# Reordering the DMA queue of a bidirectional state-space kernel: one store and four loads between two groups of copies

## The chip, the cores and the metric

One Trainium2 chip, one of its cores. The metric is the time of one execution on the device in microseconds (us). A profiled execution gives a trace of every instruction and every DMA; times inside it count from the start of its span.

## The reference

The input `x` is (8, 64, 128, 128) in float32: 8 images of 64 channels. Each row of an image (for the weights `row`) and each column (for `col`) is a sequence of 128 steps with 64 channels, and goes through a Mamba block in both directions:

```python
xz = seq @ in_w.T;  x, z = xz[..., :di], xz[..., di:]          # di = 128
x = silu(causal_conv(x, conv_w, conv_b))                        # 4 taps
dt, B, C = split(x @ xp_w.T)                                    # 4, 16 and 16 wide
delta = softplus(dt @ dt_w.T + dt_b);  A = -exp(A_log)
h = exp(delta * A) * h + (delta * x) * B                        # 16 states a channel, over time
y = sum over the states of (h * C) + x * D
out = (y * silu(z)) @ out_w.T
```

The two directions are averaged, rows and columns are averaged, and then each image is normalised over 4 groups of channels, goes through silu and gets `x` added. A second layer takes a 3x3 mean, a 64x64 product over the channels and a residual sum.

## The kernel before, in words

The work is cut into **tiles** of 4 sequences of 128 steps, so 512 positions. An image has 64 tiles: `i` = 0 to 31 are rows, 32 to 63 are columns. With 8 images that makes 512 tiles, numbered `n`. After the 64 tiles of an image comes a stage for the normalisation and the second layer (from line 399 on in the queue's program). Each of the five engines has a program of its own, written out by hand; semaphores join them. Every body function is called once per tile (`phases`, line 252, folds the middle of an image into loops), and a step of tile `n` also prepares tile `n + 1` (called `m` in places).

In a tile both directions (`d` = 0 and 1) are worked on. The 128 channels times 16 states fill 16 **units** of 128 partitions by 1024 elements: units 0 to 7 are direction 0, units 8 to 15 direction 1 (`unit_parts`, line 28). A unit goes through four engines:

- TensorE (`product`, line 469, matmuls at L482): 64 small matmuls give (delta * x) * B into one of two PSUM buffers `pb`. It waits until the scan two units before is done.
- VectorE (`scan`, line 852, L860): the recurrence along the time, into one of eight hidden buffers `hid` in the big tile `big`.
- GpSimd (`mulc`, line 1060, L1066): multiplies the hidden states by C, held in `Cb`, in place. Unit 0 of a tile first waits for `c_loaded[0]`, unit 8 for `c_loaded[1]`.
- TensorE again (`state_sum`, line 488, L495): sums the states of four units into `py`, in two halves. The first sum of a tile waits for four units of GpSimd and stands behind the product of unit 6; the product of unit 7 comes behind it.

ScalarE computes the decays, exp(delta * A), 16 activations a direction (`exps`, line 659, L664). It needs delta spread in another layout, `delta4`: quarter `h` of the channels is copied to four groups of partitions. In steps 0 to 7 of a tile it makes direction 1 of this tile, in steps 8 to 15 direction 0 of the next. Between them lie the next tile's softplus (`read_dpre`, L697 and L698, each waiting for a TensorE product, then `softplus`, L704, L707, L710) and other reads of PSUM. VectorE completes the softplus: after unit 4 `correction` (L881, which waits for L710), after unit 6 `log1p` (L885), after unit 7 `make_delta` (L889). These three read two tiles in SBUF each. The scans read one in SBUF and one in PSUM.

**The DMA queue.** All transfers of the kernel are issued by SyncE in one program (lines 277 to 422), one after the other; a wait in it holds back everything behind it. For the change these helpers matter:

- `spread_delta(m, d)` (line 316, L319): 16 copies of 64 KB from `delta` to `delta4`, each counting on `delta4_loaded[d][h]`.
- `store_c(m, par)` (line 322, L325): waits until ScalarE has put the rows of C into `c_rows`, and stores them to DRAM, two DMAs.
- `load_c(m, par, d)` (line 327, L331): waits until these stores have landed, and loads C back, spread over the partitions: four DMAs of 256 KB for one direction.
- `store_out` (line 343, L346): one store of a tile's output.
- `load_window` (line 309, L314), `load_turn` and `store_turn` (lines 334 and 338): input for a later tile, and the transposing of the image.

`body` (line 366) gives the order in a tile: once GpSimd is done with the tile before, C for direction 1 of this tile; a turn load in the first half of an image; then, when delta of the next tile is made, the spreading of direction 0, the store of the next C, the spreading of direction 1 (after ScalarE's last decay of direction 1 of this tile, which frees `delta4`), the store of the output of the tile before, C for direction 0 of the next tile (once eight units of GpSimd in this tile are done, which frees that half of `Cb`), and the window load.

Of the kernel before, what the change touches and what calls it, by code (L numbers as in the profile page):

```python
# [32 lines left out]
def build(nc, x, inT, convT, xpT, xpdt, dtT, alog, chan, outT, gn, mixT, eye, sel, statesum, groupmean, out):  # L33
# [21 lines left out]
    with ExitStack() as ctx:  # L55
# [6 lines left out]
        def sem(name):  # L62
            return ctx.enter_context(nc.semaphore(name))
# [78 lines left out]
        exp_done = sem("exp_done")  # L142
# [135 lines left out]
        def _(sp):  # L278
# [30 lines left out]
            def load_window(b, i, o, par):  # L309
                source = (x, xT)[o][bass.ds(b, 1)].rearrange("a c r w -> (a c) r w")  # L310
                rows = source[:, bass.ds((i - TILES * o) * SEQS, SEQS), :]
                for upper in range(2):
                    at = TAPS - 1 - upper
                    sp.dma_start(xw[C * upper:C * upper + C, par, :, at:at + L], rows).then_inc(window_loaded[par], 16)  # L314

            def spread_delta(m, d):
                for h in range(SLICES):
                    for c in range(SLICES):
                        sp.dma_start(delta4[32 * c:32 * c + 32, d, h, :],  # L319
                                     delta[32 * h:32 * h + 32, d, :]).then_inc(delta4_loaded[d][h], 16)  # L320

            def store_c(m, par):
                sp.wait_ge(c_read, m + 1)
                for d in range(2):
                    sp.dma_start(c_all[par, d], c_rows[32 * d:32 * d + STATES, :]).then_inc(c_stored, 16)  # L325

            def load_c(m, par, d):
                sp.wait_ge(c_stored, m * 32 + 32)
                for c in range(SLICES):
                    rows = c_all[par, d, 4 * c:4 * c + 4, :].rearrange("n t -> (n t)")  # L330
                    sp.dma_start(Cb[32 * c:32 * c + 32, d, :, :, :].rearrange("p n s t -> p (n s t)"),  # L331
                                 rows.partition_broadcast(32)).then_inc(c_loaded[d], 16)

            def load_turn(b, turn):
                pair = x[bass.ds(b, 1)].rearrange("a c h w -> h (a c) w")[:, bass.ds(2 * turn, 2), :]
                sp.dma_start(xin[:], pair).then_inc(xin_loaded, 16)

            def store_turn(b, turn):
                sp.wait_ge(xt_read, b * TURNS + turn + 1)
                pair = xT[bass.ds(b, 1)].rearrange("a c w h -> w (a c) h")[:, bass.ds(2 * turn, 2), :]  # L340
                sp.dma_start(pair, xout[:]).then_inc(xt_stored, 16)

            def store_out(b, i, o, m):
                sp.wait_ge(out_read, m + 1)
                rows = acc[bass.ds(b, 1), o].rearrange("a c r w -> (a c) r w")[:, bass.ds((i - TILES * o) * SEQS, SEQS), :]
                sp.dma_start(rows, ostage[:].rearrange("p (s t) -> p s t", s=SEQS)).then_inc(out_stored, 16)  # L346
# [19 lines left out]
            def body(b, t):  # L366
                n = t.n
                turn = FIRST_TURNS - 1 + t.i
                if not t.first:
                    sp.wait_ge(mulc_done, n * UNITS)  # L370
                load_c(n, t.par, 1)
                if t.turns:
                    sp.wait_ge(xt_ready, b * TURNS + turn)
                    load_turn(b, turn)
                if t.has1:
                    sp.wait_ge(delta_made, n + 2)
                    spread_delta(n + 1, 0)
                    sp.wait_ge(c_loaded[1], n * 64)
                    store_c(n + 1, 1 - t.par)
                    sp.wait_ge(exp_done, n * 32 + 32)  # L380
                    spread_delta(n + 1, 1)
                if not t.first:
                    store_out(b, t.i - 1, t.o_last, n - 1)
                if t.has1:
                    sp.wait_ge(mulc_done, n * UNITS + 8)
                    load_c(n + 1, 1 - t.par, 0)
                if t.has3:
                    if t.o3 == 1 and t.o2 == 0:
                        sp.wait_ge(xt_stored, (b + 1) * (TURNS * 16))
                    sp.wait_ge(z_ready, n + 2)  # L390
                    load_window(b, t.i + 3, t.o3, 1 - t.par)
                if t.turns:
                    store_turn(b, turn)
# [4 lines left out]
            for b in phases(sp, start, body, flush):  # L398
                end = b * PER_IMAGE + PER_IMAGE
                sp.wait_ge(out_stored, end * 16)  # L400
                sp.sem_inc(tiles_over)
                for h in range(2):
                    rows = acc[bass.ds(b, 1), 0].rearrange("a c r w -> (a c) r w")[:, HALF * h:HALF * h + HALF, :]
                    sp.dma_start(xrec[C * h:C * h + C, :].rearrange("p (r w) -> p r w", w=W), rows).then_inc(r_loaded, 16)
                    cols = acc[bass.ds(b, 1), 1].rearrange("a c w r -> (a c) w r")[:, :, HALF * h:HALF * h + HALF]
                    sp.dma_start(col_all[C * h:C * h + C, :, :], cols).then_inc(r_loaded, 16)
                image = x[bass.ds(b, 1)].rearrange("a c h w -> (a c) h w")
                for h in range(2):
                    sp.dma_start(g_all[C * h:C * h + C, 1:1 + HALF, 1:1 + W],
                                 image[:, HALF * h:HALF * h + HALF, :]).then_inc(g_loaded, 16)  # L410

                sp.wait_ge(g_done, b * 8 + 2)
                sp.dma_start(g_all[0:C, GR - 1, 1:1 + W], g_all[C:P, 1, 1:1 + W]).then_inc(halo_loaded, 16)
                sp.dma_start(g_all[C:P, 0, 1:1 + W], g_all[0:C, GR - 2, 1:1 + W]).then_inc(halo_loaded, 16)
                result = out[bass.ds(b, 1)].rearrange("a c h w -> (a c) (h w)")
                for c in range(4):
                    sp.wait_ge(final_done, b * 16 + 4 * c + 4)
                    for h in range(2):
                        sp.dma_start(result[:, h * PIX + c * (PIX // 4):h * PIX + (c + 1) * (PIX // 4)],
                                     xrec[C * h:C * h + C, c * (PIX // 4):(c + 1) * (PIX // 4)]  # L420
                                     ).then_inc(stored, 16)
# [730 lines left out]
```

## Time and profile before

| what | value |
|---|---|
| median of 3 runs | 29932.19 us (29924.79 to 29986.78) |
| the profiled execution | 30027.19 us |
| its span, first to last instruction | 30025.5 us |
| TensorE (PE) matmuls busy | 25729.3 us (86%) |
| VectorE (DVE) busy | 25675.9 us (86%) |
| GpSimd (POOL) busy | 22977.7 us (77%) |
| ScalarE (ACT) busy | 16769.4 us (56%) |
| mean granted TensorE clock | 0.810 |
| DMA | 2669.42 MB, mean 89 GB/s |

The busy times are unions over the whole span. In the rows below `PE` is a matmul, `PEld` a weight load, `SPq` the issue of a DMA by SyncE, and `Cb<-c_scratch` what is written and what is read. "Idle before" names what released the engine. "issue" is time in which the engine waited for nothing that the profile shows.

### The profile page before, as it was taken

Reading aid. Unit: us, or ns where it says so; the run is one execution under the profiler, and the core shown is the slowest. Engines: PE = TensorE matmul, PEld = TensorE weight load, DVE = VectorE, ACT = ScalarE, POOL = GpSimd, SP = SyncE. Lnnn points to the kernel's source line nnn. Section 1 sums busy time; section 2 is a strip of 40 time slices with the busy share of each in tenths; the row PEclk is TensorE's granted clock in tenths of the full one; section 3 lists DMA queues with packets and bytes.
Section 4 is the critical chain, followed back from the end, with each engine's and each line's share of the span. In section 5 each row is a group of like instructions: output and inputs, shape, how many; then the busy total and the mean of one; then the engine's idle time right before and its main releaser. Section 6 shows DMA issues by size and latency. Waiting matters only on the chain.

```text
span 30025.5 us, 1382893 instructions
## 1 busy us (share of the span) xinstructions
PE 25729.3 (86%) x615700; PEld 14220.5 (47%) x615700; DVE 25675.9 (86%) x14889; ACT 16769.4 (56%) x25555; POOL 22977.7 (77%) x9284
## 2 busy tenths in 40 slices
PE   7898788897899878888788987888878888788987
PEld 4444444454454444444444444444444444444454
DVE  7888888888888888888888898888888888888888
ACT  5555455555555545555455564555545565455554
POOL 6888768887688876888768886778867888678886
PEclk8888778887888878888788887888878888788887
DMA  3443433434344443444434444444343443444444
GB/s 81 92 90 87 90 88 89 90 88 89 88 90 90 90 87 88 91 90 89 87 89 93 90 89 87 91 89 91 87 85 89 93 91 88 85 91 91 90 89 86
DMA packets 1630662, 2669.42 MB, mean 89 GB/s; under 512 B 516736, under 2 KB 911504, under 8 KB 1485200
## 3 DMA queue, kind: packets, MB, share of 16 engines
q1 hardware_dynamic: 1625488, 2586.82, 39.4%
q8 instruction: 4909, 80.43, 1.2%
q14 instruction: 265, 2.17, 0.0%
HBM read 1343.26 MB, written 167.77 MB: 50 GB/s over the span
## 4 chain that ended last, share of the span: by engine, by line
PE 39%; issue 17%; DVE 15%; SPq 12%; ACT 6%; DMA 5%; POOL 4%; DVEq 0%; ACTq 0%; POOLq 0%
PE pb L482 16%; SPq L319 10%; PE py L495 9%; DVE big L860 7%; PE pre L444 5%; POOL big L1066 4%; DMA Cb<-c_scratch 3%; DVE Bm L899 2%; ACT big L664 2%; PE pre L436 2%; DMA delta<-delta 2%; DVE delta L889 2%; PE py L503 1%; PE pt L448 1%; PE pt L453 1%
## 5 line engine op out<-in xcount | busy, mean ns | idle before, releaser
L1066 POOL TENSOR_TENSOR big<-big,Cb 128x1024 f32<-128x1024 f32 x8192 | 21019.7, 2594 | 5421.0 <-DMA Cb<-c_scratch 3695.6
L860 DVE TENSOR_TENSOR_SCAN big<-big,pb 128x1024 f32<-128x1024 f32 x8192 | 18499.7, 2274 | 2638.3 <-PE pb L482 2571.4
L664 ACT ACTIVATE big<-delta,A_s 128x508 f32<-128x508 f32 x16384 | 10533.6, 706 | 4862.7 <-DMA delta<-delta 4760.0
L482 PE MATMUL pb<-Bm,duT 32*32 32x128 f32 x524288 | 11209.1, 307 | 2090.6 <-DVE big L860 1585.2
L482 PEld LDWEIGHTS pb<-Bm,duT 32*32 32x32 f32 x524288 | 8632.0, 116 | 7062.7 <-issue 7004.4
L495 PE MATMUL py<-big,sum_s 128*32 128x256 f32 x65536 | 5488.7, 461 | 456.0 <-POOL big L1066 428.4
L495 PEld LDWEIGHTS py<-big,sum_s 128*32 128x32 f32 x65536 | 1956.5, 125 | 3800.4 <-issue 2563.3
L436 PE MATMUL pre<-xw,conv_w 128*128 128x512 f32 x4096 | 2416.2, 674 | 108.8 <-DMA xw<-in_x_dram 94.2
L899 DVE TENSOR_TENSOR Bm<-pt,sum_s 128x2048 f32<-128x2048 f32 x1024 | 2316.0, 2262 | 84.7 <-PE pt L453 84.7
L732 ACT ACTIVATE ostage<-pre 64x512 f32<-64x512 f32 x512 | 303.2, 592 | 3421.5 <-PE pre L508 3421.5
L444 PE MATMUL pre<-u,dt_w 128*128 128x512 f32 x2048 | 1926.6, 1040 | 74.8 <-ACT delta L698 60.3
L697 ACT ACTIVATE tmp<-pre,chan_s 128x512 f32<-128x512 f32 x1024 | 700.6, 684 | 1860.7 <-PE pre L444 1858.4
L1072 POOL TENSOR_TENSOR u<-tmp 128x1024 f32<-128x1024 f32 x504 | 1195.9, 2373 | 653.0 <-ACT tmp L677 652.8
L503 PE MATMUL py<-u,D_w 128*128 128x512 f32 x2048 | 1423.8, 783 | 5.2 <-issue 5.2
L881 DVE SCALAR_TENSOR_TENSOR tmp<-tmp 128x1024 f32<-128x1024 f32 x512 | 1175.9, 2297 | 223.1 <-ACT tmp L710 220.9
L453 PEld LDWEIGHTS pt<-B_w,u 128*128 128x128 f32 x8192 | 1070.3, 201 | 618.7 <-ACT duT L715 368.6
L453 PE MATMUL pt<-B_w,u 128*128 128x16 f32 x8192 | 1122.5, 270 | 182.0 <-ACT duT L715 136.2
L448 PE MATMUL pt<-ident,du 128*128 128x128 f32 x4096 | 787.2, 323 | 333.1 <-ACT xout L727 306.3
L671 ACT ACTIVATE tmp<-tmp 128x1024 f32<-128x1024 f32 x504 | 530.5, 1053 | 864.5 <-DVE tmp L866 862.4
L436 PEld LDWEIGHTS pre<-xw,conv_w 128*128 128x128 f32 x4096 | 635.6, 194 | 675.2 <-issue 543.6
L877 DVE TENSOR_TENSOR zs<-py,zs 128x512 f32<-128x512 f32 x512 | 351.9, 687 | 618.5 <-PE py L495 618.5
L683 ACT ACTIVATE tmp<-tmp 128x512 f32<-128x512 f32 x512 | 323.1, 631 | 885.8 <-DVE tmp L872 885.8
(92 smaller groups left out, 14607.1 us busy)
## 6 DMA issues: line engine op xcount, KB each, us to landing
delta<-delta SPq DMA_DIRECT2D x16384, 64.0 KB, 2.0
Cb<-c_scratch SPq DMA_DIRECT2D x4096, 256.0 KB, 6.8
xw<-in_x_dram SPq DMA_DIRECT2D x512, 128.0 KB, 5.7
acc_scratch<-ostage SPq DMA_DIRECT2D x512, 128.0 KB, 2.4
xw<-xT_scratch SPq DMA_DIRECT2D x512, 128.0 KB, 5.8
big<-acc_scratch SPq DMA_DIRECT2D x32, 2048.0 KB, 26.8
xin<-in_x_dram SPq DMA_DIRECT2D x256, 128.0 KB, 6.7
xT_scratch<-xout SPq DMA_DIRECT2D x256, 128.0 KB, 5.7
```

What stands on the lines that cost most here:

```text
L319: sp.dma_start(delta4[32 * c:32 * c + 32, d, h, :], delta[32 * h:32 * h + 32, d, :]).then_inc(delta4_loaded[d][h], 16)
L436: mm = pe.matmul(pre[:, :], w, window(par, shift), start=(part == 0), stop=(part == 1))
L444: pe.matmul(pre[:, :], dt_w[:, o, :], u[:, par, direction, :], start=True, stop=True).then_inc(dpre_ready, 1)
L453: mm = pe.matmul(pt[:, k * STATES:(k + 1) * STATES], u[:, par, d, k * P:(k + 1) * P], B_w[:, o, :], start=True, stop=True)
L482: mm = pe.matmul(to[32 * c:32 * c + 32, :, STEP * k:STEP * k + STEP], duT[r:r + 32, d, k, 32 * h:32 * h + 32], Bm[r:r + 32, d, k, 4 * c:4 ...
L495: mm = pe.matmul(py[32 * h:32 * h + 32, 2 * sp * L:2 * sp * L + 2 * L], sum_s[:, :], v[:, :, L - 1::-1] if d else v, start=False, stop=(gr ...
L503: pe.matmul(py[:, :], D_w[:, o, :], v[:, :, ::-1, ::-1] if d else v, start=(d == 0), stop=False, skip_group_check=True)
L664: act.activation(decay[:, d, h, :, nh, 1:L], step, ACT.Exp, scale=A_s[:, o, h, nh:nh + 1]).then_inc(exp_done, 1)
L860: dve.tensor_tensor_scan(hid[:, unit % 8, :], a, pb[:, unit % 2].rearrange("p s t -> p (s t)"), 0.0, ALU.mult, ALU.add).then_inc(scan_done, 1)
L899: dve.tensor_tensor(Bm[:, d, :, :, :].rearrange("p k n t -> p (k n) t"), pt[:, 0:BLOCKS * STATES].unsqueeze(2).to_broadcast([P, BLOCKS * S ...
L1066: pool.tensor_tensor(v, v, Cb[:, d, :, 2 * sp:2 * sp + 2, :].rearrange("p n s t -> p s n t"), ALU.mult).then_inc(mulc_done, 1)
L1072: pool.tensor_tensor(u[:, par], v, sigmoid, ALU.mult).then_inc(u_ready, 1)
```

## The change

In `body` of SyncE's program the wait for the decays and the spreading of direction 1 move behind the store of the output and behind the loads of C for direction 0 of the next tile. The waits of these loads (for GpSimd's eighth unit, and inside `load_c` for the landing of the rows of C) now stand ahead of the spreading. Everything else is as before, the other engines' programs too.

```diff
--- before.py
+++ after.py
@@ -377,13 +377,13 @@
                     spread_delta(n + 1, 0)
                     sp.wait_ge(c_loaded[1], n * 64)
                     store_c(n + 1, 1 - t.par)
-                    sp.wait_ge(exp_done, n * 32 + 32)
-                    spread_delta(n + 1, 1)
                 if not t.first:
                     store_out(b, t.i - 1, t.o_last, n - 1)
                 if t.has1:
                     sp.wait_ge(mulc_done, n * UNITS + 8)
                     load_c(n + 1, 1 - t.par, 0)
+                    sp.wait_ge(exp_done, n * 32 + 32)
+                    spread_delta(n + 1, 1)
                 if t.has3:
                     if t.o3 == 1 and t.o2 == 0:
                         sp.wait_ge(xt_stored, (b + 1) * (TURNS * 16))
```

## Rows read from the trace of the kernel before

**Rows 1.** The page, the chain that ended last: shares of the span by engine.

```profile
PE 39%; issue 17%; DVE 15%; SPq 12%; ACT 6%; DMA 5%; POOL 4%; DVEq 0%; ACTq 0%; POOLq 0%
```

**Rows 2.** The list of waits: engine line waited for: us in total, times, longest us.

```profile
POOL big L1066 <- DMA Cb<-c_scratch: 3695.6, 484, 26.8
...
ACT tmp L697 <- PE pre L444: 1858.4, 767, 4.8
...
PE pb L482 <- issue: 452.6, 412, 5.0
...
PE py L495 <- POOL big L1066: 428.4, 288, 10.1
...
DVE tmp L881 <- ACT tmp L710: 220.9, 309, 1.5
```

**Rows 3.** The timeline of SP's issues at a boundary: start us, us, what.

```profile
1056.99 0.90 SPq L325 DMA_DIRECT2D c_scratch<-c_rows  x2
1057.94 12.31 SPq L319 DMA_DIRECT2D delta<-delta  x16
1070.52 0.56 SPq L346 DMA_DIRECT2D acc_scratch<-ostage  x1
1071.30 1.80 SPq L331 DMA_DIRECT2D Cb<-c_scratch  x4
1073.37 1.45 SPq L314 DMA_DIRECT2D xw<-in_x_dram  x2
...
1076.32 2.70 SPq L331 DMA_DIRECT2D Cb<-c_scratch  x4
```

**Rows 4.** The timeline of POOL: start us, us, what, idle before.

```profile
1025.94 27.23 POOL L1066 TENSOR_TENSOR big<-big,Cb 128x1024 f32<-128x1024 f32 x10 [8.54 <-DMA Cb<-c_scratch]
...
1071.88 1.28 POOL L1076 TENSOR_TENSOR zs<-tmp 128x512 f32<-128x512 f32 x1
1078.57 11.75 POOL L1066 TENSOR_TENSOR big<-big,Cb 128x1024 f32<-128x1024 f32 x5 [5.41 <-DMA Cb<-c_scratch]
```

**Rows 5.** The view of DMA issues: count, KB each, median us to landing.

```profile
delta<-delta SPq DMA_DIRECT2D x16384, 64.0 KB, 2.0
...
c_scratch<-c_rows SPq DMA_DIRECT2D x1024, 32.0 KB, 1.7
```

**Rows 6.** The queue's own waits: us in total, times, longest.

```profile
SPq L319 <- DVE delta L889: 10569.2, 512, 29.5
```

**Rows 7.** The timeline of DVE at the same boundary.

```profile
1071.23 6.64 DVE L860 TENSOR_TENSOR_SCAN big<-big,pb 128x1024 f32<-128x1024 f32 x3 [1.76 <-PE pb L482]
...
1085.60 2.29 DVE L860 TENSOR_TENSOR_SCAN big<-big,pb 128x1024 f32<-128x1024 f32 x1 [0.37 <-PE pb L482]
1088.18 3.22 DVE L881 SCALAR_TENSOR_TENSOR tmp<-tmp 128x1024 f32<-128x1024 f32 x1 [0.30 <-ACT tmp L710]
```

**Rows 8.** Groups of instructions: busy us, mean ns, idle before.

```profile
L881 DVE SCALAR_TENSOR_TENSOR tmp<-tmp 128x1024 f32<-128x1024 f32 x512 | 1175.9, 2297 | 223.1 <-ACT tmp L710 220.9
...
L885 DVE TENSOR_TENSOR tmp<-tmp 128x1024 f32<-128x1024 f32 x512 | 739.7, 1445 | 0.3
...
L889 DVE TENSOR_TENSOR delta<-delta,tmp 128x1024 f32<-128x1024 f32 x512 | 718.0, 1402 | 0.3
```

**Rows 9.** The lines L881 and L885 alone: ns min/median/max.

```profile
L881 DVE SCALAR_TENSOR_TENSOR tmp<-tmp x512: 1198/2278/7865, 113.1 to 29756.6; 128x1024 f32<-128x1024 f32 x171
...
L885 DVE TENSOR_TENSOR tmp<-tmp x512: 1190/1436/3360, 114.4 to 29765.6; 128x1024 f32<-128x1024 f32 x171
```

**Rows 10.** One stretch: busy us, granted clock, DMA share, GB/s.

```profile
1076.00:1082.00 6.00, 2.47 (x66) 1.08 (x53) 3.02 (x2) 2.11 (x4) 3.43 (x2) 0.90 1.10 227
```

**Rows 11.** The timeline of PE inside a product (L482).

```profile
1080.32 0.45 PE L482 MATMUL pb<-Bm,duT 32*32 32x128 f32 x15 [3.53 <-issue]
```

**Rows 12.** The timeline of ACT after the boundary.

```profile
1070.27 2.55 ACT L664 ACTIVATE big<-delta,A_s 128x508 f32<-128x508 f32 x4 [0.21 <-issue]
...
1082.68 0.69 ACT L697 ACTIVATE tmp<-pre,chan_s 128x512 f32<-128x512 f32 x1 [4.58 <-PE pre L444]
```

## The prediction

> **What bounds the kernel now.** I read the chain of waits first: no engine owns it; TensorE, the issue time between instructions, VectorE and the queue take turns [rows 1]. So a change is worth what it takes from the one place where each tile waits. Then the list of waits [rows 2]: GpSimd stands still 3695.6 us in 484 stretches, 7.6 us each, nearly one per tile, until C (`Cb`) has landed. I then followed one tile boundary. The queue [rows 3] issues, after delta's direction 0, the rows of C, the 16 copies of direction 1 (1057.94, 12.31 us), the output, and only at 1071.30 the next tile's loads of C for direction 0. GpSimd is free at 1073.16 (1071.88 + 1.28) and starts the tile at 1078.57, five microseconds later [rows 4]. There are 504 such boundaries (63 in each of 8 images), and in all of them the change acts alike.
>
> But who waits for GpSimd? TensorE's sums over the states do, 288 times, 428.4 us together [rows 2]. VectorE's scans have eight hidden buffers and don't at once. So most of the 7.6 us is idle time of an engine that is not last; what it is worth lies in what a late GpSimd does afterwards.
>
> **The change, step by step.** Nothing is added or removed: 16 issues move behind one store and four loads, and behind two waits.
>
> The queue. In the tile shown, the rows of C go out from 1056.99 to 1057.89, the second of them about 1057.4, and land 1.7 us after issue [rows 3, 5]: 1059.1. The output store (0.56) fits into that. The four loads take 1059.2 to 1061.0 (1.80), the 16 copies 1061.1 to 1073.4 (12.31). The window load then starts near 1073.6 against 1073.37: what follows, with the direction 1 loads of C (1076.32), shifts by a few tenths, and after it the queue waits for the next delta, 10569.2 us in 512 tiles, 20.6 each [rows 6]. The new wait for the rows of C is the only added one; it delays the copies by 1.3 us within the 3.2 us that they come later. The other wait, for eight finished products on GpSimd, is met: the ten from 1025.94 take 27.23, so the eighth ends near 1047.7 [rows 4]. Cost on the path: nothing; the cover is those 20.6 us.
>
> C. The first load was followed by GpSimd's start after 7.27 us (1078.57 - 1071.30) [rows 3, 4]; issued at 1059.2 it is there at 1066.5, before the tile's first scan ends at 1073.4 (of three from 1071.23, 6.64 us) [rows 7]. The wait on `Cb` goes for direction 0; late next is the scan. GpSimd then follows VectorE unit by unit from the start, where now it catches up only at the fifth or sixth unit.
>
> Term 1, the correction (L881). It reads two tiles in SBUF. Its least time is 1198 ns, its mean 2297, so 1099 ns x 512 = 563 us are lost in it, and in 309 tiles it first waits for ScalarE, 220.9 us together: 784 us [rows 2, 8, 9]. The boundary shown tells why: the scan before it ends at 1087.89, it starts at 1088.18, takes 3.22 us and ends at 1091.40, 1.08 us after GpSimd's run of five products ended (1090.32) [rows 4, 7]. It waited for the product in progress and then took its own 1.2. The obvious reading is that an early GpSimd is no longer in its way: -563 us. I don't take it. In the 309 tiles in which ScalarE is the later one, the caught-up GpSimd is released by the same scan and begins unit 4 while VectorE waits; the correction then gets in one product (11.75/5 = 2.35 us [rows 4]) after the scan. 309 x 2.35 = 726 us, and nothing in the other 203: the term is 726 - 784 = -58 us. Bounds: -563 (never blocked), +419 (always: 512 x 2.35 = 1203, less 784).
>
> The Trainium skill, "SBUF — State Buffer", section "Who interferes with whom", says that a VectorE instruction with two SBUF inputs and a reading GpSimd instruction exclude each other, whole instruction against whole instruction, and that issue order decides who blocks. By it the term is the -58; read as mere crowding it would be -563. The trace agrees as far as the 3.22 us above go.
>
> Term 2, the two later operations of the same kind (L885, L889). Means 1445 and 1402 ns against a least time of 1190: 255 x 512 + 212 x 512 = 239 us [rows 8, 9] (L889's least taken as L885's). Both follow a scan whose predecessors they depend on are long done, so against a caught-up GpSimd they start first. I take all of it, -239; bounds 0 and -239.
>
> Term 3, TensorE's waits for GpSimd: 428.4 us in 288 tiles [rows 2]. They fall on the first sum of a tile, behind which the product for unit 7 stands; its scan usually comes two operations later anyway. I take a fifth, -80; bounds 0 and -428.
>
> Term 4, the crowding of the DMA engines. Between 1076 and 1082 they are full (share 1.10, 227 GB/s) [rows 10]; the megabyte of direction 0 lies right in front of the megabyte of direction 1. In that stretch a product stops in its middle for 3.53 us with nothing to wait for but its own instructions [rows 11]; such stops of L482 are 452.6 us in the span [rows 2]. Now the first megabyte travels some 12 us sooner, beside the copies. The second burst stays, so I take -60; bounds 0 and -453.
>
> Term 5, the copies of direction 1, 3.2 us later. ScalarE takes up their first quarter at 1070.27 [rows 12]. After the change it is issued by 1064.2 (1061.1 + 12.31/4), lands 2.0 later [rows 5], and even behind the loads of C (1066.5) at about 1068.5. That is under 2 us of margin. If it is missed, ScalarE's later wait for TensorE (4.58 us at 1082.68 [rows 12]) takes it up. Of 1024 such reads 767 had a wait [rows 2]; the other 257 have no cover. I put half of these at half a microsecond: +60. Bounds: 0 and +504 (a full microsecond in each tile).
>
> The Trainium skill, "DMA: Bandwidth & Descriptors", section "Queues, rings and completion order", says that each DMA engine takes a queue's descriptors in order. That speaks against the change: the copies can't overtake the loads of C. No row here shows such a pair one behind the other.
>
> Sum: -58 - 239 - 80 - 60 + 60 = -377 us. The profiled execution took 30027 us (span 30025.5); less 377 this is 29650. It lies 95 us over the median of the runs, 29932, so the forecast for a median is 29555 us, 1.3% less.
>
> **The rivals.** (a) The correction comes free: it is ready before the scan ends in most tiles, VectorE always goes first, and term 1 is -563. Then 29932 - 563 - 239 - 80 = 29050. For it: 203 tiles are so now, and an earlier C changes nothing for the worse in ScalarE's work. Against: ScalarE's lateness comes from the TensorE product that it waits for [rows 12], and that stays.
>
> (b) Nothing: GpSimd's lateness is made up before anyone needs it, and terms 2 to 4 are small or balanced by 5: 29930, within 60 us. For it: only 428.4 us of waits name GpSimd. Against: terms 2 and 3 are time that rows show on VectorE and TensorE.
>
> (c) Slower: the product of unit 4 starts ahead of the correction in nearly all tiles. Term 1 is +419, and with -239 - 80 it gives 30032, up to 30351 if these gains fail too. It decides at the point where 2.35 us x the blocked tiles makes up for 784 + 319 us: 469 of 512, against 309 now. ScalarE need only be later by tenths, and term 5 delays it just there.
>
> (d) Slower by the copies: ScalarE waits at the start of each tile for direction 1 longer than its waits for TensorE cover; each uncovered microsecond is 504 us, so 1 us of it ends at 29932 - 437 + 504 = 29999, 2 us at 30503. Against: the 4.58 us.
>
> (e) That the order doesn't change what it says is hardly possible: C's loads need only rows that are stored by then.
>
> **How the numbers follow.** Forecast 0.55, (a) 0.14, (b) 0.12, (c) 0.11, (d) 0.08. A run of this kernel can tell some 0.2%, 60 us, from nothing. The forecast and (a) are faster: 0.69; (b) is the same: 0.12; (c) and (d) are slower: 0.19. The forecast's own range is 29300 to 29800. The range reaches down nearly to (a) and up past (b) and the mild ends of (c) and (d): 29150 to 30130.
>
> **What would show it.** In the profile after: GpSimd's wait on `Cb` falls from 3695.6 to a few hundred and its wait for the scan rises; the loads of C stand ahead of the 16 copies, and the next window load within half a microsecond of its old place. Term 1 is right if L881's mean stays near 2.3 us or above and rises where ScalarE is late; a mean near 1.2 is (a), one over 3 is (c). Terms 2: L885 and L889 near 1190. Term 3: TensorE's waits for GpSimd under 100 us. Term 4: L482's stops under 453. Term 5: ScalarE's waits for delta copies, where they now all belong to direction 0, must not appear at L664 at the start of a tile. I am wrong if the time rises though GpSimd starts early, for then an early GpSimd costs VectorE more than a late one costs TensorE.

## The result and the profile after

| | before | after |
|---|---|---|
| median | 29949.83 us (4 runs, with one beside the changed kernel) | 29744.0 us (29719.9 to 29760.17, 4 runs) |
| ratio | | 0.993, 95% interval 0.9912 to 0.9947 |
| the profiled execution | 30027.19 us | 29741.08 us |
| mean granted TensorE clock in it | 0.810 | 0.824 |

The changed kernel is 0.7% faster, 206 us between the medians, 286 us between the two profiled executions. Forecast were 377 us less, 29555 us; the direction and the range hold, the size was nearly double. A second group of runs (e0_after below) gave the ratio 0.9929 (0.9916 to 0.9943), and again 205 us.

The list of waits of the changed kernel, beside [rows 2]; columns as there:

```profile
POOL big L1066 <- DVE big L860: 5070.0, 3146, 4.1
...
ACT tmp L697 <- PE pre L444: 1561.2, 610, 4.0
...
PE pb L482 <- issue: 385.7, 449, 3.3
...
DVE tmp L881 <- ACT tmp L710: 290.4, 358, 3.1
...
POOL big L1066 <- DMA Cb<-c_scratch: 212.3, 8, 27.0
...
PE py L495 <- POOL big L1066: 81.5, 19, 8.0
```

GpSimd's wait for C is gone but for the 8 first tiles of the images (3695.6 to 212.3 us), and what is late next is the scan (5070.0 us). TensorE hardly waits for GpSimd any more (428.4 to 81.5). The stops of L482 are a little less (452.6 to 385.7). One row went the wrong way: the correction waits for ScalarE in 358 tiles for 290.4 us, where it was 309 and 220.9.

The groups of instructions, against [rows 8]:

```profile
L881 DVE SCALAR_TENSOR_TENSOR tmp<-tmp 128x1024 f32<-128x1024 f32 x512 | 1209.8, 2363 | 291.7 <-ACT tmp L710 290.4
...
L885 DVE TENSOR_TENSOR tmp<-tmp 128x1024 f32<-128x1024 f32 x512 | 623.7, 1218 | 0.3
...
L889 DVE TENSOR_TENSOR delta<-delta,tmp 128x1024 f32<-128x1024 f32 x512 | 617.7, 1206 | 0.3
```

L885 and L889 are within 30 ns of their least time now. L881 is not: 2363 ns, a little longer than before. The queue at one boundary of the changed kernel, as in [rows 3]:

```profile
1097.87 0.91 SPq L325 DMA_DIRECT2D c_scratch<-c_rows  x2
1099.06 0.56 SPq L346 DMA_DIRECT2D acc_scratch<-ostage  x1
1100.04 2.54 SPq L331 DMA_DIRECT2D Cb<-c_scratch  x4
1102.63 11.42 SPq L319 DMA_DIRECT2D delta<-delta  x16
1114.32 1.48 SPq L314 DMA_DIRECT2D xw<-in_x_dram  x2
...
1117.37 1.70 SPq L331 DMA_DIRECT2D Cb<-c_scratch  x4
```

The loads of C now stand ahead of the copies, at 1100.04, and the copies last until 1114.05 (1102.63 + 11.42). The direction 1 loads go out 19.5 us behind the store of the rows (1117.37 - 1097.87), as before (19.3 in [rows 3]). GpSimd, VectorE and ScalarE in the tile that follows, one view of each engine's timeline:

```profile
1110.86 1.26 POOL L1076 TENSOR_TENSOR zs<-tmp 128x512 f32<-128x512 f32 x1
1112.09 4.68 POOL L1066 TENSOR_TENSOR big<-big,Cb 128x1024 f32<-128x1024 f32 x2
...
1126.33 2.36 POOL L1066 TENSOR_TENSOR big<-big,Cb 128x1024 f32<-128x1024 f32 x1 [2.46 <-DVE big L860]
```

```profile
1123.96 2.29 DVE L860 TENSOR_TENSOR_SCAN big<-big,pb 128x1024 f32<-128x1024 f32 x1 [0.37 <-PE pb L482]
1126.56 3.21 DVE L881 SCALAR_TENSOR_TENSOR tmp<-tmp 128x1024 f32<-128x1024 f32 x1 [0.31 <-ACT tmp L710]
...
1136.27 1.19 DVE L885 TENSOR_TENSOR tmp<-tmp 128x1024 f32<-128x1024 f32 x1
```

```profile
1109.69 2.55 ACT L664 ACTIVATE big<-delta,A_s 128x508 f32<-128x508 f32 x4 [1.16 <-DMA delta<-delta]
...
1125.49 1.04 ACT L710 ACTIVATE tmp<-tmp 128x1024 f32<-128x1024 f32 x1
```

GpSimd goes from one tile into the next without a gap (1110.86 + 1.26 = 1112.12). Its product of unit 4 is released by the scan that ends at 1126.25 and starts at 1126.33. ScalarE's L710 ends at 1126.53, and the correction starts at 1126.56, 0.23 us behind the product. It then takes 3.21 us and ends at 1129.77, 1.08 us behind the product's end at 1128.69. The first row of ScalarE is term 5: it waits 1.16 us for the first quarter of the copies.

The last row of the table is a difference that the prediction had no term for. In the kernel before, a stretch in the tile that starts at 2600 us shows where it lies. These are two rows of TensorE's timeline and one of busy time by stretch (PE, PEld, DVE, ACT, POOL, then the granted clock, DMA share and GB/s):

```profile
2622.45 1.07 PE L495 MATMUL py<-big,sum_s 128*32 128x256 f32 x16 [2.40 <-POOL big L1066]
2623.45 1.82 PE L482 MATMUL pb<-Bm,duT 32*32 32x128 f32 x64
```

```profile
2624.00:2647.00 23.00, 23.00 (x364) 11.14 (x348) 14.98 (x9) 8.70 (x14) 18.48 (x8) 0.50 0.28 66
```

TensorE stands still for 2.40 us until GpSimd is done, and then the granted clock is 0.50, the lower of its two levels (1.2 of 2.4 GHz), for the next 23 us, in which TensorE is busy all the time. I added up the time at this level in the stretch from 23 to 46 us behind each tile's first scan, over the 504 tiles that have another behind them in their image. In the kernel before it is 1.4 us in the mean of the 302 tiles in which L495 did not wait for GpSimd, 6.1 us in that of the 202 in which it did, 1655 us together; in the changed kernel it is 585 us together. Outside this stretch it hardly changes. So a late GpSimd costs TensorE more than the waits themselves. How much of the 206 us this is, no run splits off.

### The profile page after: what moved, and what is told of

It reads as the page before. It is cut to its first block, busy times and chain, and to the rows that moved or that the text cites. A ratio compares the mean times of both kernels' runs of the same rounds, so it can differ in the third digit from the quotient of the medians.

```text
span 29739.5 us, 1382893 instructions
## 1 busy us (share of the span) xinstructions
PE 25411.2 (85%) x615700; PEld 14187.2 (48%) x615700; DVE 25479.8 (86%) x14889; ACT 16770.1 (56%) x25555; POOL 22668.1 (76%) x9284
## 4 chain that ended last, share of the span: by engine, by line
PE 39%; issue 20%; DVE 18%; ACT 8%; SPq 6%; POOL 5%; DMA 4%; DVEq 1%; ACTq 0%; POOLq 0%
PE pb L482 17%; DVE big L860 9%; PE py L495 8%; PE pre L444 6%; POOL big L1066 5%; SPq L319 5%; DVE Bm L899 3%; ACT big L664 3%; DMA delta<-delta 2%; DVE delta L889 2%; PE pt L453 1%; PE pt L448 1%; DVE tmp L885 1%; PE pre L436 1%; PE py L503 1%
## 5 line engine op out<-in xcount | busy, mean ns | idle before, releaser
L1066 POOL TENSOR_TENSOR big<-big,Cb 128x1024 f32<-128x1024 f32 x8192 | 20727.3, 2542 | 5463.1 <-DVE big L860 5070.0
L860 DVE TENSOR_TENSOR_SCAN big<-big,pb 128x1024 f32<-128x1024 f32 x8192 | 18499.4, 2274 | 2511.6 <-PE pb L482 2430.2
L482 PE MATMUL pb<-Bm,duT 32*32 32x128 f32 x524288 | 11197.7, 306 | 2507.9 <-DVE big L860 2062.9
L482 PEld LDWEIGHTS pb<-Bm,duT 32*32 32x32 f32 x524288 | 8626.8, 116 | 7392.9 <-issue 7334.4
L495 PE MATMUL py<-big,sum_s 128*32 128x256 f32 x65536 | 5320.4, 449 | 113.1 <-POOL big L1066 81.5
L495 PEld LDWEIGHTS py<-big,sum_s 128*32 128x32 f32 x65536 | 1918.8, 122 | 3303.1 <-issue 2515.9
L436 PE MATMUL pre<-xw,conv_w 128*128 128x512 f32 x4096 | 2341.3, 654 | 109.2 <-DMA xw<-in_x_dram 92.9
L697 ACT ACTIVATE tmp<-pre,chan_s 128x512 f32<-128x512 f32 x1024 | 698.2, 682 | 1570.5 <-PE pre L444 1561.2
L881 DVE SCALAR_TENSOR_TENSOR tmp<-tmp 128x1024 f32<-128x1024 f32 x512 | 1209.8, 2363 | 291.7 <-ACT tmp L710 290.4
L877 DVE TENSOR_TENSOR zs<-py,zs 128x512 f32<-128x512 f32 x512 | 351.8, 687 | 593.7 <-PE py L495 593.5
```

Source lines behind the costliest of these rows:

```text
L436: mm = pe.matmul(pre[:, :], w, window(par, shift), start=(part == 0), stop=(part == 1))
L482: mm = pe.matmul(to[32 * c:32 * c + 32, :, STEP * k:STEP * k + STEP], duT[r:r + 32, d, k, 32 * h:32 * h + 32], Bm[r:r + 32, d, k, 4 * c:4 ...
L495: mm = pe.matmul(py[32 * h:32 * h + 32, 2 * sp * L:2 * sp * L + 2 * L], sum_s[:, :], v[:, :, L - 1::-1] if d else v, start=False, stop=(gr ...
L860: dve.tensor_tensor_scan(hid[:, unit % 8, :], a, pb[:, unit % 2].rearrange("p s t -> p (s t)"), 0.0, ALU.mult, ALU.add).then_inc(scan_done, 1)
L881: dve.scalar_tensor_tensor(tmp2[:], tmp2[:], -1.0, tmp0[:], ALU.add, ALU.subtract).then_inc(corr_done, 1)
L1066: pool.tensor_tensor(v, v, Cb[:, d, :, 2 * sp:2 * sp + 2, :].rearrange("p n s t -> p s n t"), ALU.mult).then_inc(mulc_done, 1)
```

## The experiments

Every ratio is against the kernel before, timed in the same group of runs. Theory A is that of the prediction: the time hangs on what GpSimd is doing at the moment at which VectorE's operations with two SBUF inputs are ready. Theory B puts the gain down to the load of the DMA engines. In the groups of instructions, L881's held-up time is its mean less 1198 ns, times 512; with its wait for ScalarE I call the sum **L881's loss**: 581 + 291 = 872 us in e0_after. Losses are of the profiled execution, times are medians. Cuts in an edit are marked with `...`; where an edit moves lines, the line numbers of its rows move too.

**e0_after**, the changed kernel again.

> The changed kernel again, as the measure for the others of this group. Every theory: 0.993 of the kernel before, within 0.002, so near 29740 us.

Measured: 29727.92 us, ratio 0.9929 (0.9916 to 0.9943).

**e1_gate**, the product of unit 4 waits for the correction.

```diff
 for s in range(UNITS):
+    if s == 4 and t.has1:
+        pool.wait_ge(corr_done, n + 2)
     mulc(n, s)
```

> The changed kernel, but GpSimd's product of unit 4 waits until VectorE's correction (L881) is done. Theory A (the early GpSimd is what pays, and the gain is partly eaten because the product of unit 4 starts ahead of the correction and holds it up in some 360 of 512 tiles): the mean of L881 falls from 2363 ns to about 1210, that is 590 us less on VectorE; some of it is lost where the scan behind it then waits for TensorE, so 350 to 550 us faster than the changed kernel, 29200 to 29400. Its wait for ScalarE (290 us) stays. Theory B (the gain is one of the DMA engines' load; who of VectorE and GpSimd goes first does not matter to the end): L881 gets short too, but the time stays within 60 us of the changed kernel.

Measured: 29132.27 us, ratio 0.9736 (0.9723 to 0.9749), 596 us below e0_after, somewhat more than theory A had asked. Its groups of instructions, and its timeline of POOL and DVE around the fifth unit:

```profile
L881 DVE SCALAR_TENSOR_TENSOR tmp<-tmp 128x1024 f32<-128x1024 f32 x512 | 623.5, 1218 | 253.3 <-ACT tmp L710 251.9
```

```profile
1132.05 4.72 POOL L1066 TENSOR_TENSOR big<-big,Cb 128x1024 f32<-128x1024 f32 x2 [4.29 <-DVE tmp L881]
```

```profile
1130.69 1.20 DVE L881 SCALAR_TENSOR_TENSOR tmp<-tmp 128x1024 f32<-128x1024 f32 x1
```

L881's loss falls from 872 to 10 + 252 = 262 us, by 610, and the time by 596: nearly all of it lies on the path. GpSimd pays with 4.29 us of idle time and nobody waits for it (TensorE's sums 77.8 us, against 85.7 in e0_after). So the changed kernel still held a loss three times the size of what the change brought. Theory B, with its 60 us, can't give this.

**e2_hold3**, the changed order with a GpSimd that is made late.

```diff
 for s in range(UNITS):
+    if s == 0:
+        pool.wait_ge(scan_done, n * UNITS + 3)
     mulc(n, s)
```

> The changed order of the queue, but GpSimd's first product of each tile waits until the third scan of the tile (unit 2) is done, so it starts some 9 us into the tile, two microseconds sooner than in the kernel before, and catches up at the fifth unit. Theory A: most of what the change gained through L885, L889 and TensorE's wait for GpSimd is lost again; L881 falls on a running product in most tiles; 29850 to 29950 us. Theory B: the loads of C still travel early, so the gain stays, 29700 to 29780 us.

Measured: 29362.06 us, ratio 0.981 (0.9798 to 0.9823). Both expectations are wrong: a late GpSimd made the kernel 366 us faster than e0_after. Its row tells why:

```profile
L881 DVE SCALAR_TENSOR_TENSOR tmp<-tmp 128x1024 f32<-128x1024 f32 x512 | 890.2, 1739 | 245.6 <-ACT tmp L710 244.0
```

Its loss is 277 + 244 = 521 us, 351 less than e0_after's. Its timeline of GpSimd from the third scan of a tile on:

```profile
1120.09 12.63 POOL L1066 TENSOR_TENSOR big<-big,Cb 128x1024 f32<-128x1024 f32 x5 [5.18 <-DVE big L860]
```

Five products take 12.63 us, so the fourth is near its end when the scan of unit 4 is done. Tile by tile: in 440 of 504 tiles the correction meets the fourth product, which by the median began 1.71 us before, so it waits for the last tenths of it. I had taken a late GpSimd to mean a random meeting. It is not lateness that counts but where in the tile it puts the edges of the products.

**e7_hold4**, one scan later still (`+ 4` in place of `+ 3`).

> As e2_hold3, but the first product of a tile waits for the fourth scan (unit 3), so it starts some 13 us into the tile, two later than in the kernel before. Theory A, as e2_hold3 left it (what counts is what GpSimd is doing at the moment the correction is ready): GpSimd then runs products end to end across that moment, the correction meets one at a random place and L881 is 1.8 to 2.4 us in the mean, L885 and L889 are held up again, and TensorE waits for GpSimd once more (over 400 us): 29750 to 30100 us. Theory B (the DMA engines' load): 29700 to 29780 us, as the changed kernel.

Measured: 30286.8 us, ratio 1.0122 (1.0107 to 1.0138): slower than the kernel before, and beyond what theory A had asked.

```profile
L881 DVE SCALAR_TENSOR_TENSOR tmp<-tmp 128x1024 f32<-128x1024 f32 x512 | 1485.0, 2900 | 236.9 <-ACT tmp L710 234.9
```

```profile
PE py L495 <- POOL big L1066: 715.2, 448, 7.9
```

The loss is 871 + 235 = 1106 us: now a product starts just as the correction gets ready. In 494 of 504 tiles it is held up, mostly by the third product (426 tiles), which by the median began 0.29 us before it. L885 and L889 are held up again (768.3 and 666.9 us busy), as theory A had it, and TensorE's wait for GpSimd is back too, with 715.2 us; the granted clock is the lowest of all runs, 0.794 to 0.800. GpSimd's first product starts 9.0 us behind the tile's first scan in e2_hold3 and 12.7 us in e7_hold4 (medians; 3.7 in e0_after and 11.3 in the kernel before), with the queue's program unchanged, and between the two lie 925 us. They can be named: 585 us of L881's loss, 184 of L885 and L889, 151 of the scans' wait for TensorE (2352.8 and 2504.2 us). Theory B, by which both would be near the changed kernel, is out as the whole account. What the DMA engines' load adds to the change's own 206 us, no run splits off.

**e5_gate_before**, the wait of e1_gate in the queue's old order.

> The kernel before (its order of the queue), with GpSimd's product of unit 4 waiting for the correction as in e1_gate. Theory A: GpSimd is still 7 us late there, so the correction usually meets the product of unit 2 or 3, which the wait does not touch, and the late GpSimd is made later still; L881 stays above 1.8 us, and the time is within 0.5% of the kernel before, 29800 to 30050 us. Then the early loads of C are what makes the wait pay. A rival: the wait alone is the gain, whatever the order of the queue; then 29350 to 29500 us.

Measured: 29866.62 us, ratio 0.9976 (0.9964 to 0.9987). L881 stays at 2136 ns:

```profile
L881 DVE SCALAR_TENSOR_TENSOR tmp<-tmp 128x1024 f32<-128x1024 f32 x512 | 1093.4, 2136 | 223.0 <-ACT tmp L710 220.3
```

The same wait brings 0.24% in the old order and 2.0% in the new one. In 442 of 504 tiles the correction here meets a product of units 0 to 3, which the wait doesn't touch. Only a GpSimd that has caught up can be held back at the right unit.

**e9_act_first**, ScalarE's L707 and L710 ahead of the two decays of step 5. **e13_act_before**, the same in the queue's old order.

```diff
 for s in range(UNITS):
+    if s == 5 and t.has1:
+        softplus(m, 1)
+        softplus(m, 2)
     if s < 8:
         ...
-        if s == 5:
-            softplus(m, 1)
-            softplus(m, 2)
```

> The changed kernel without the extra wait, but ScalarE does the last two softplus steps (L707, L710) before the two decays of step 5 instead of behind them, so the correction is ready 1.3 us sooner. Theory A: in most tiles it is then ready when the scan of unit 4 ends, VectorE goes first, the waits of L881 for ScalarE fall from 290 to under 100 us and its mean from 2333 ns to 1.2 to 1.7 us: 29100 to 29450 us. If who is first is settled otherwise: L881 stays above 2.2 us and the time within 60 us of the changed kernel.

> The kernel before (its order of the queue) with ScalarE's last two softplus steps ahead of the decays of step 5, as in e9_act_first. Theory A: the correction is ready when the scan of unit 4 ends, but GpSimd is late there and has a product running, so L881 stays held up, 1.8 to 2.4 us; what goes are its waits for ScalarE (220 us) and a little more: 29600 to 29850 us. If the early softplus alone makes the gain of e9_act_first (-670 us against the changed kernel) whatever the queue's order: 29260 us.

Measured: e9_act_first 29058.15 us, ratio 0.97 (0.9687 to 0.9714); e13_act_before 29808.21 us, ratio 0.9945 (0.9931 to 0.9959). The row of L881 in the first and in the second, and what GpSimd and VectorE do in the first:

```profile
L881 DVE SCALAR_TENSOR_TENSOR tmp<-tmp 128x1024 f32<-128x1024 f32 x512 | 662.1, 1293 | 34.0 <-ACT tmp L710 32.7
```

```profile
L881 DVE SCALAR_TENSOR_TENSOR tmp<-tmp 128x1024 f32<-128x1024 f32 x512 | 1084.5, 2118 | 7.7 <-ACT tmp L710 6.7
```

```profile
1112.06 1.20 DVE L881 SCALAR_TENSOR_TENSOR tmp<-tmp 128x1024 f32<-128x1024 f32 x1
```

```profile
1112.22 3.24 POOL L1066 TENSOR_TENSOR big<-big,Cb 128x1024 f32<-128x1024 f32 x1 [3.39 <-DVE big L860]
```

No wait holds GpSimd here. The correction is ready when the scan ends, starts 0.16 us ahead of the product, takes its 1.20, and this time the product is the one that lasts longer, 3.24 us against the 2.36 above. The loss is 49 + 33 = 82 us, 790 below e0_after, the time 670 below; the scans take part of it back, as they wait 203 us longer for TensorE (2372.9 and 2575.7 us). In the old order the correction is ready just as early (6.7 us of waits) and still takes 2118 ns, for GpSimd is in the middle of an earlier unit. It gains 0.55% there and 2.3% here. This is rival (a) of the prediction, made true by ScalarE.

**e3_split**, the first quarter of the direction 1 copies ahead of the store and the loads.

```diff
     store_c(n + 1, 1 - t.par)
+    sp.wait_ge(exp_done, n * 32 + 32)
+    spread_delta(n + 1, 1, range(1))
 if not t.first:
     store_out(b, t.i - 1, t.o_last, n - 1)
 if t.has1:
     sp.wait_ge(mulc_done, n * UNITS + 8)
     load_c(n + 1, 1 - t.par, 0)
-    sp.wait_ge(exp_done, n * 32 + 32)
-    spread_delta(n + 1, 1)
+    spread_delta(n + 1, 1, range(1, SLICES))
```

(`spread_delta` gets the quarters to copy as a third argument.)

> The changed kernel, but the first four of the 16 direction 1 copies (quarter 0) go out before the output store and the loads of C, the other twelve behind them. Theory A: ScalarE's waits for copies at the start of a tile (0.9 us in the mean tile in the changed kernel) vanish, its last softplus step (L710) comes sooner by a part of that, L881's wait for it falls from 290 us back toward 220, and GpSimd still starts right behind the first scan; 29600 to 29720 us. Theory B: the copies stand partly out of the crowd, so within 40 us of the changed kernel. A third possibility (the lateness is covered, since ScalarE waits for TensorE just after): the waits vanish, the time does not move.

Measured: 29813.15 us, ratio 0.995 (0.9937 to 0.9964), slower than e0_after by 85 us. Line numbers are one higher in it; its list of waits:

```profile
DVE big L861 <- PE pb L483: 2534.6, 2100, 8.5
```

```profile
DVE tmp L882 <- ACT tmp L711: 232.6, 319, 2.2
```

The correction's wait fell from 291 to 233 us as asked, in 319 tiles instead of 351, but L881's mean did not (2351 ns), so its loss is 823 us against 872. Nor is ScalarE's wait for the copies at the start of a tile gone, as had been expected: the one for the first quarter is (3.8 us, from 473.9), but the second quarter now comes late in 313 tiles, 276 us. And the scans wait 162 us longer for TensorE (2372.9 us in e0_after). The loads of C now go out 2.6 us later, nearer the tile's first products. I sorted the gaps over 0.4 us between two matmuls of one product (the kind in [rows 11]) by unit: from e0_after to e3_split they rise in unit 1 from 24 to 135 us and fall in unit 0 from 89 to 6. The waits of the scans go the same way: unit 1 from 245 to 373 us, unit 0 from 100 to 55. So here the stops do cost time, where TensorE sets the pace.

**e4_store_only** and **e14_loads_only**, the two halves of the change: only the output store ahead of the copies, or only the loads.

> The kernel before with half of the change: the output store goes ahead of the direction 1 copies, the loads of C stay behind them. Both theories: the store is one issue of 0.56 us and nobody waits for it, so the same as the kernel before within 0.2%, 29870 to 30000 us, and GpSimd still waits some 3700 us for C. If the store carries the change, it gives 29740 us.

> The other half of the change: the loads of C go ahead of the direction 1 copies, the output store stays behind them. Both theories, if the halves add up: the store alone cost 0.16% (e4_store_only), so the loads alone bring the change's 0.7% and that back, 0.991 to 0.9935 of the kernel before, 29690 to 29760 us. If the store's place matters for the change (it fills the wait for the rows of C to land): nearer the kernel before, over 29780 us. GpSimd's waits for C are gone in either case.

Measured: the store alone 30005.08 us, ratio 1.0016 (1.0007 to 1.0026); the loads alone 29722.51 us, ratio 0.991 (0.9895 to 0.9925). The halves add up (1.0016 x 0.991 = 0.9926). The loads are the change; the store ahead of the copies costs 0.16%, and its cause wasn't looked for.

**e11_gate_act**, the changed kernel with both repairs, and **e12_act_gate_late**, the same with the direction 1 loads of C later.

```diff
-    if not t.first:
-        sp.wait_ge(mulc_done, n * UNITS)
+    sp.wait_ge(mulc_done, n * UNITS + 5)
     load_c(n, t.par, 1)
```

> The changed kernel with both repairs, GpSimd's wait of e1_gate and the early softplus of e9_act_first. Theory A: both take the same loss; after e9_act_first only 95 ns a tile of holding up are left (49 us), so 0 to 60 us below e9_act_first, 29000 to 29060 us.

> e11_gate_act, with the loads of C for direction 1 behind GpSimd's fifth product of the tile, some 20 us into the tile instead of 8, when TensorE has slack (the form of e8_gate_late1 that can be run). If the stops inside TensorE's products come from full DMA engines: those in units 3 and 5 (100 us of 319 in e9_act_first) vanish, and the time is 30 to 120 us below e11_gate_act. Otherwise the same within 40 us, or slower if C for unit 8 now comes too late.

(e8_gate_late1, which the second names, was not run.) Measured: e11_gate_act 28933.57 us, ratio 0.9664 (0.9649 to 0.968), the fastest here. It is 125 us below e9_act_first, more than expected, though L881 only falls to 1228 ns, 33 us; the two intervals nearly meet. The scans wait 114 us less for TensorE (2575.7 and 2461.8 us), and the granted clock goes with that: 0.820 to 0.826 in the executions of e11_gate_act, 0.811 to 0.819 in those of e9_act_first. Where the two meet, the times do too: 28987.09 and 29013.88 us at 0.819, 29011.83 us at 0.820. Why the clock is lower in e9_act_first isn't shown. e12_act_gate_late 29088.15 us, ratio 0.9714 (0.9701 to 0.9728), 155 us slower. By the same sorting, the stops in unit 5 fall from 128 to 1 us, and those in units 8 to 11 rise from 15 to 116: the stops follow the load of the DMA engines, as term 4 had it. What such a stop waits for can be read from the trace too. Of the 807 stops in these two runs all but one end between 1.0 and 1.9 us behind the end of a packet of the queue of kind `instruction` (at a random moment the last such packet is 3 us back, by the median). Its row on the page of e11_gate_act, with packets, MB and share of the 16 engines' span:

```profile
q8 instruction: 4908, 80.41, 1.2%
```

So TensorE stands still until its next instructions have come, and they come through the same DMA engines. The stops cost where they were, and where they went it cost more: the scans of units 5 to 7 wait 132 us less for TensorE, those of units 8 to 12 wait 212 us more. That is more than the stops moved; the clock fell there as well, with 1134 us at the lower level from 23 to 46 us into the tiles, against 582. The list of waits of e12_act_gate_late, in which line numbers are one lower:

```profile
DVE big L859 <- PE pb L481: 2544.6, 2320, 8.5
```

against 2461.8 us in e11_gate_act, 83 of the 155 us.

## Why the prediction was right in direction and too large

- **The queue** did as worked out: loads of C ahead (in the tile shown 2.2 us behind the rows of C, as forecast), the window load and the direction 1 loads in their old places. GpSimd's wait for C fell to 212.3 us.
- **Term 1** is the step that failed, in size and in sign: -58 forecast, from 309 x 2.35 - 784. Measured in the two profiles: L881's loss went from 784 to (2363 - 1198) ns x 512 + 290 = 887 us, +103. The mechanism was as put: the correction is held up in 343 of the 358 tiles in which ScalarE is the later one, and in 6 of the other 146; e1_gate, e2_hold3, e7_hold4 and e9_act_first move L881's loss by -610, -351, +234 and -790 us against e0_after, and the time by -596, -366, +559 and -670 (+559 has L885, L889 and TensorE's waits in it). What I mis-sized is the number of tiles in which ScalarE is the later one: I kept it at 309, and it rose to 358; at 2.35 us each that gives 841, so +57. The other 46 us are 2.44 us in place of 2.35 in each of them, and 14 us in the tiles where ScalarE isn't late. The change makes ScalarE late itself: see term 5. The Trainium skill ("SBUF — State Buffer", "Who interferes with whom") has issue order decide who blocks; e9_act_first and the changed kernel show both orders, 1.20 and 3.24 us against 3.21 and 2.36.
- **Term 2** held: 1218 and 1206 ns, (227 + 196) ns x 512 = -217 us, -239 forecast.
- **Term 3**: the waits went from 428.4 to 81.5 us, as forecast; how much of that reached the end was not measured by itself. That the clock falls with these waits was in no term.
- **Term 4**: stops 452.6 to 385.7, -67 us against -60. That the sums agree is in part luck: by unit the stops fell from 230 to 119 us in unit 5 and from 68 to 27 in unit 3, and 106 us came up in unit 0, where there had been none. e12_act_gate_late shows that the cause is right and that the sum of the stops is no price.
- **Term 5**: I gave the late copies under 2 us of margin and called it covered. They missed it: ScalarE waits for the first quarter in 338 tiles, 466 us together (18 tiles and 5.9 us in the kernel before; 1.16 us in the row above). The cover I named does take most of it up (L697 waits 1561.2 us instead of 1858.4), but in the remaining tiles it reaches L710, and so L881, whose own wait rose by 70 us. e3_split takes the first quarter's wait away and gets 58 us of that back, but only 49 of L881's loss. So the late copies are shown for about half of the +103; what the rest comes from is open. The +60 came out near the 70 by luck, for it was put on the reads that had no wait, and it acts through term 1.

With term 1 as measured the sum is -377 + 161 = -216 us. That it is so near the -206 between the medians is luck, as it counts the late copies twice, in the +103 and in the +60. VectorE's rows give a better account, for its busy and idle time make up the span. Of the 286 us between the two profiled executions, L881 has +103, L885 and L889 -217, the idle time before the scans -127 (2638.3 and 2511.6 us, nearly all of it waits for TensorE), that before L877, which also waits for TensorE, -25, and all else -20. So terms 3, 4 and 5, forecast as -80 together, brought -172 with the clock that no term had, and hid more than half of the error in term 1.

Of the rivals, (c) was the one that shared the truth: the product ahead of the correction, in 343 tiles and not in the 469 from which it would have decided. "Nothing" (b) is ruled out by the interval. Term 3's own share, the clock's, and e4_store_only's 0.16% stay open.

## What to carry to other kernels

When two engines exclude each other for whole instructions, freeing one of them early is worth little by itself: ask which of the two is released first at each meeting, and move the release (an earlier producer, or a wait on the engine that has time) rather than the amount of work. Here the early C was worth 0.7% by itself, and 3.4% with both repairs, while each repair without the early C brought 0.24 and 0.55% (both together without it were not run). And a row of waits on an engine that isn't last (3695.6 us here, for 206 gained) tells little of the gain; count instead what that engine does to its neighbours once it is on time, their clock included.

## What was not expected of the hardware

Holding GpSimd's first product back by 5.3 us a tile made the kernel 366 us faster, and by 3.8 us more made it 925 us slower again (e2_hold3, e7_hold4): the time is a steep function of where the products' edges fall. The stops inside TensorE's products are waits for instructions, and they follow the stretch in which the DMA engines are full, from unit 5 to units 8 to 11 when one megabyte is moved by 13 us (128 to 1 and 15 to 116 us). And where TensorE stood still for GpSimd, the lower clock was granted for 6.1 us of the stretch that followed, against 1.4 us where it had not (kernel before).
